# Interleaving the passes of neighbouring jobs on VectorE, and moving a minimum to GpSimd, in a fused attention and FP4 feed-forward kernel

**Trace summary.** One profiled execution on the slowest core, in us unless ns is written; L12 is line 12 of the kernel. 1 busy time (PEld: TensorE's weight loads), 2 busy tenths in 40 slices (PEclk: granted clock), 3 DMA queues, 4 the chain that ended last, 5 costly groups with the idle time before them and its releaser, 6 DMA issues.

```text
span 1970.8 us, 33673 instructions; the slowest of 8 cores (1960.8 to 1970.8 us)
## 1 busy us (share of the span) xinstructions
PE 1692.0 (86%) x9837; PEld 852.2 (43%) x10016; DVE 1532.3 (78%) x2712; ACT 791.3 (40%) x1202; POOL 643.5 (33%) x522
## 2 busy tenths in 40 slices
PE   1688888888893699899998999889999899998998
PEld 1333343433441344444444444444444444444444
DVE  7588898888972788787887778887787877887874
ACT  3355555555551233333333333333333333333332
POOL 6345455555542122232222222223222232222322
PEclk9899899999997799999999999999999999999999
DMA  9644444344327011121111211111111112111211
GB/s 206 154 117 144 135 140 133 122 150 149 101 80 199 28 47 49 44 71 53 44 49 44 68 56 44 49 44 60 60 49 48 45 59 64 45 49 44 69 45 38
DMA packets 147764, 157.51 MB, mean 80 GB/s; under 512 B 95617, under 2 KB 116097, under 8 KB 147330
## 3 DMA queue, kind: packets, MB, share of 16 engines
q1 hardware_dynamic: 140162, 146.95, 24.6%
q0 software_dynamic: 7424, 8.40, 2.9%
HBM read 124.40 MB, written 39.32 MB: 83 GB/s over the span
## 4 chain that ended last, share of the span: by engine, by line
DVE 27%; PE 24%; issue 11%; POOL 2%; SPq 2%; DMA 2%; ACT 1%; DVEq 1%; ACTq 0%; POOLq 0%
PE psG L1029 6%; PE psH L1035 6%; DVE bsc L858 6%; PE psD L1074 5%; PE psD L1119 4%; DVE hs L873 4%; DVE hs L852 3%; DVE bsc L861 3%; DVE brs L864 3%; DVE xf L873 2%; DVE hs L875 2%; SPq L769 2%; POOL xq L804 2%; DVE hs L866 1%; DVE xf L875 1%
## 5 line engine op out<-in xcount | busy, mean ns | idle before, releaser
L804 POOL TENSOR_TENSOR hq<-hs,bsc 128x512 bf16<-128x512 f32 x192 | 189.1, 985 | 782.0 <-DVE hs L875 767.1
L1029 PE MATMUL psG<-wgT,xqT 128*128 128x512 bf16 (+1 forms) x1472 | 333.3, 365 | 7.0 <-ACT hs L962 2.2
L1035 PE MATMUL psH<-wuT,xqT 128*128 128x512 bf16 (+1 forms) x1505 | 335.6, 362 | 1.6
L1074 PE MATMUL psD<-wdT,hqT 128*128 128x512 bf16 x1375 | 324.0, 380 | 1.8
L954 ACT ACTIVATE zz<-hs 128x512 bf16<-128x512 f32 x192 | 114.0, 594 | 386.8 <-DVE hs L866 386.7
L1035 PEld LDWEIGHTS psH<-wuT,xqT 128*128 128x128 bf16 x1536 | 151.0, 98 | 155.4 <-issue 1.9
L1029 PEld LDWEIGHTS psG<-wgT,xqT 128*128 128x128 bf16 x1536 | 150.2, 100 | 156.4 <-issue 14.2
L852 DVE TENSOR_TENSOR hs<-hs,psH 128x512 f32<-128x512 f32 x192 | 123.2, 642 | 109.5 <-PE psH L1035 78.8
L309 POOL TENSOR_TENSOR ws<-ws,brs 128x1024 f32<-128x1024 f32 (+1 forms) x68 | 131.2, 1930 | 180.4 <-DVE ws L403 173.0
L1074 PEld LDWEIGHTS psD<-wdT,hqT 128*128 128x128 bf16 x1408 | 131.4, 98 | 129.5 <-issue 1.3
L1119 PE MATMUL psD<-wP,xam 128*128 128x512 bf16 x512 | 154.6, 457 | 25.8 <-ACT xam L982 25.8
(11 more groups left out here) (92 smaller groups left out, 2569.3 us busy)
## 6 DMA issues: line engine op xcount, KB each, us to landing
x_sb<-x SPq DMA_DIRECT2D x32, 512.0 KB, 4.0
xf<-x SPq DMA_DIRECT2D x32, 512.0 KB, 4.4
xres<-x SPq DMA_DIRECT2D x32, 512.0 KB, 3.5
out<-xres SPq DMA_DIRECT2D x64, 256.0 KB, 2.0
ws<-wg SPq DMA_DIRECT2D x22, 512.0 KB, 3.7
ws<-wu SPq DMA_DIRECT2D x22, 512.0 KB, 3.8
ws<-wd SPq DMA_DIRECT2D x16, 512.0 KB, 4.5
xnT_d<-xnT SPq DMA_DIRECT2D x8, 1024.0 KB, 6.7
```

Of the source, the lines that this page charges most:

```text
L804: e.tensor_tensor(dst.rearrange("p (b k) -> p b k", k=16), source(n).rearrange("p (b k) -> p b k", k=16), bsc2[:, n % 4, 0:nb].unsqueeze(2 ...
L1029: mm = e.matmul(psG[m % 2][:, 0:w], xqT[:, j % 2, kc, :], wgT[:, kc, s0:s0 + w], start=(kc == 0), stop=(kc == KC - 1))
L1035: mm = e.matmul(psH[m % 2][:, 0:w], xqT[:, j % 2, kc, :], wuT[:, kc, s0:s0 + w], start=(kc == 0), stop=(kc == KC - 1))
L1074: mm = e.matmul(psD[:, 512 * h:512 * h + 512], hqT[:, m % 4, c, :], wdT[:, gk, 512 * h:512 * h + 512], start=(gk == 0), stop=(gk == DC - 1))
```

**Starting point.**

| | before |
|---|---|
| time, median of 3 | 1973.92 us (1970.63 to 2070.95) |
| the profiled execution: time / span | 1972.53 us / 1970.8 us |
| spans of the eight cores | 1960.8 to 1970.8 us |
| PE / DVE / ACT / POOL busy | 86% / 78% / 40% / 33% |
| 100 to 300 us: PE / DVE / ACT / POOL busy, of 200 | 169.41 / 169.45 / 113.27 / 102.99 us |
| 300 to 590 us, of 290 | 251.43 / 244.86 / 165.48 / 149.53 us |
| 1000 to 1900 us, of 900 | 831.38 / 715.23 / 320.98 / 229.64 us |
| granted TensorE clock, 1000 to 1900 us | 0.97 |

**Task.**

```python
xn = layernorm(x)
q, k = elu(xn @ Wq.T) + 1, elu(xn @ Wk.T) + 1      # = max(min(exp(t), 1), t + 1)
v = xn @ Wv.T
attn = (q @ (k^T v)) / max(q . sum(k), 1e-6)       # per head, 16 heads of 64
s = (attn + conv3(xn)) @ Wp.T + bp
fq(t) = FP4 grid of t / scale, times scale         # scale: max |t| of 16, / 6
h = silu(fq(xn) @ fq(wg).T) * (fq(xn) @ fq(wu).T)  # 2816 wide
out = x + s * silu(fq(h) @ fq(wd).T)
```

**Change tried.** In both phases VectorE's `front(n)` and `back(n)` become steps in which the grid passes of the job before stand between the small operations of the next. In phase 1 the exp goes straight into k_tm or qst, GpSimd takes the minimum with 1 there (`cap`), VectorE adds 1 and takes the maximum in one operation, and the matmul that added 1 goes; the turns stand behind a unit's matmuls, and GpSimd's products are issued two tasks ahead. In phase 2 ScalarE takes the absolutes of x one segment later, behind the gate, and both halves of the projection stand ahead of the turns of x.

```diff
 # phase 1, GpSimd
+                def cap(s):
+                    for _, kind, a, b in units_of(s) if s >= 0 else []:
+                        if kind != "V":
+                            n = e_index(kind, a, b)
+                            e.wait_ge(expd, n + 1)
+                            e.tensor_scalar(home(kind, a, b), home(kind, a, b), 1.0, None,
+                                            ALU.min).then_inc(capped, 1)
...
                 for s in range(NSLOT):
+                    cap(s - 1)
                     if w is not None:
-                        e.wait_ge(wback, w + 1)
-                        if w + 1 < NW:
-                            product(w + 1)
                         output(w)
+                        if w + 2 < NW:
+                            product(w + 2)
...
 # phase 1, VectorE, per slot
-                        back(w)
+                        grid_up(w)
                     if tile_of(s - 1) is not None:
                         shift(tile_of(s - 1))
                     if s:
-                        leave(s - 1)
-                    if w is not None and w + 2 < NW:
-                        front(w + 2)
-                    if tile_of(s) is not None:
-                        moments(tile_of(s))
+                        leave(s - 1, 0)
+                    if w is not None:
+                        grid_down(w)
+                    if s:
+                        leave(s - 1, 1)
+                    front(w + 3 if w is not None and w + 3 < NW else None, i)
...
-                            e.scalar_tensor_tensor(qst[:, m % 3, :], ex[:, n % 2, :], 1.0, psU[u % 4][:],
-                                                   ALU.min, ALU.max).then_inc(q_up, 1)
+                        e.wait_ge(capped, e_index(kind, a, b) + 1)
+                        e.scalar_tensor_tensor(home(kind, a, b), psU[u % 4][:], 1.0, home(kind, a, b),
+                                               ALU.add, ALU.max).then_inc(k_up if kind == "K" else q_up, 1)
...
 # phase 1, ScalarE
-                            e.activation(ex[:, n % 2, :], psU[u % 4][:], AF.Exp,
-                                         bias=less[:]).then_inc(expd, 1)
+                            if kind == "K" and a >= 2:
+                                e.wait_ge(kvacc, a - 1)
+                            if kind == "Q" and 8 * a + b >= 3:
+                                e.wait_ge(q_st[(8 * a + b) % 3], 16 * ((8 * a + b) // 3))
+                            e.activation(home(kind, a, b), psU[u % 4][:], AF.Exp).then_inc(expd, 1)
...
 # phase 1, TensorE
-                    if tile_of(s - 2) is not None:
-                        turn(("x", tile_of(s - 2)))
...
-                        if kind != "V":
-                            mm = e.matmul(psU[u % 4][:], ones[0:1, :], ones[0:1, :].unsqueeze(1).broadcast_to([1, 4, P]),
-                                          start=False, stop=True)
                         mm.then_inc(unit, 1)
-                        if u % 2 == 0 and task_of(s - 1) is not None:
+                        if u % 2 == 0 and tile_of(s - 2) is not None:
+                            turn(("x", tile_of(s - 2)))
+                        if u % 2 and task_of(s - 1) is not None:
                             turn(("w", task_of(s - 1)))
...
 # phase 2, VectorE: step(n, b, rest)
+                e.tensor_reduce(bsc2[:, n % 4, 0:nb], blk3, AX.X, ALU.max,
+                                apply_absolute_value=True).then_inc(most, 1)
+                if b is not None:
+                    grid_up(b)
+                e.wait_ge(most, n + 1)
+                e.tensor_scalar(bsc2[:, n % 4, 0:nb], bsc2[:, n % 4, 0:nb], 1.0 / 6.0, 1e-12,
+                                ALU.mult, ALU.max).then_inc(scaled, 1)
+                if b is not None:
+                    grid_down(b)
+                e.wait_ge(scaled, n + 1)
+                e.reciprocal(brs2[:, n % 2, 0:nb], bsc2[:, n % 4, 0:nb]).then_inc(recip, 1)
+                if rest is not None:
+                    attend_max(*rest)
+                e.wait_ge(recip, n + 1)
                 e.tensor_tensor(blk3, blk3, brs2[:, n % 2, 0:nb].unsqueeze(2).broadcast_to([P, nb, 16]),
                                 ALU.mult).then_inc(prod, 1)
+                if rest is not None:
+                    attend_divide(*rest)
...
-                    front(n)
-                    if k == 1 and j:
-                        attend(j - 1, 2)
-                    if k or j:
-                        back(n - 1)
+                    rest = {5: (j, 0), 0: (j - 1, 1), 1: (j - 1, 2)}.get(k)
+                    step(n, n - 1 if j or k else None, rest if j or k == 5 else None)
                     if k in (1, 2) and j + 1 < NT:
-                        front(n + 1)
-                        back(n)
+                        step(n + 1, n)
...
 # phase 2, ScalarE
                     gate(j, k)
+                    if k in (2, 3) and j + 1 < NT:
+                        absolute(job["x", j + 1, k - 2])
...
+                    absolute(job["h", j, k])
                     if k == 4 and j + 1 < NT:
                         evac_x(j + 1)
-                    absolute(job["h", j, k])
                     if k == 0 and j + 1 < NT:
                         norm(j + 1)
-                    if k in (1, 2) and j + 1 < NT:
-                        absolute(job["x", j + 1, k - 1])
...
 # phase 2, TensorE, behind segment 4
                     project(j - 1, 0)
+                    project(j - 1, 1)
                 if j + 1 < NT:
                     turn_x(j + 1)
-                if j:
-                    project(j - 1, 1)
```

More of the change, by code:

```diff
@@ L177, in build_program @@
             expd = sm1("expd")
+            capped = sm1("capped")
             v_up = sm1("v_up")
@@ L181, in build_program @@
             kvacc = sm1("kvacc")
+            parts = sm1("parts")
+            aggr = sm1("aggr")
+            wmost = sm1("wmost")
+            wscaled = sm1("wscaled")
+            wraised = sm1("wraised")
             wfront = sm1("wfront")
@@ L203, in e_index, with home @@
                 return (a // GT) * 16 + (a % GT) * 2 + b if kind == "K" else a * 16 + 8 + b
+            def home(kind, a, b):
+                if kind == "K":
+                    return k_tm[:, a % 2, 512 * b:512 * b + 512]
+                return qst[:, (8 * a + b) % 3, :]
             def bank_free(e, u):
@@ L296, in gpsimd1 @@
                 e.memset(v_tm[:, :, :, 128:130], 1.0).then_inc(made, 1)
-                e.memset(less[:], -1.0).then_inc(made, 1)
-                e.wait_ge(made, 6)
+                e.wait_ge(made, 5)
                 def deviation(i):
@@ L331, in gpsimd1 @@
                 output(LEAD - 1)
+                product(LEAD + 1)
                 for s in range(NSLOT):
@@ L346, in gpsimd1 @@
                         zero(e, g // (ST // GT) - 1)
+                cap(NSLOT - 1)
+                e.wait_ge(capped, 16 * NG)
                 e.wait_ge(wout, NW)
@@ L364, in vector1, with part @@
             def vector1(e):
-                s_ = Signal(v_seq)
-                def moments(i):
+                def part(i):
                     e.wait_ge(x_in[i % 2], 16 * (i // 2 + 1))
@@ L371, in moments, with gather, variance @@
                     for h in range(2):
[L372 to L375, removed]
+                        e.bn_stats(bn[:, i % 2, h, :], x_sb[:, i % 2, 512 * h:512 * h + 512]
+                                   ).then_inc(parts, 1)
+                def gather(i):
+                    e.wait_ge(parts, 2 * i + 2)
+                    e.bn_aggr(mv[:, i % 2, :], bn[:, i % 2].rearrange("p a b -> p (a b)")
+                              ).then_inc(aggr, 1)
+                def variance(i):
+                    e.wait_ge(aggr, i + 1)
                     e.tensor_scalar(mv[:, i % 2, 1:2], mv[:, i % 2, 1:2], EPS, None,
@@ L382, in shift, with front, grid_up @@
                                            ALU.mult, ALU.mult).then_inc(xst, 1)
[L384 to L397, removed]
+                def front(w, i=None):
+                    if i is not None:
+                        part(i)
+                    if w is not None:
+                        sw = tasks[w][3]
+                        nb = sw // 16
+                        e.wait_ge(w_in[w % 4], 16 * (w // 4 + 1))
+                        e.tensor_reduce(bsc[:, w % 4, 0:nb],
+                                        ws[:, w % 4, 0:sw].rearrange("p (b k) -> p b k", k=16),
+                                        AX.X, ALU.max, apply_absolute_value=True).then_inc(wmost, 1)
+                    if i is not None:
+                        gather(i)
+                    if w is not None:
+                        e.wait_ge(wmost, w + 1)
+                        e.tensor_scalar(bsc[:, w % 4, 0:nb], bsc[:, w % 4, 0:nb], 1.0 / 6.0, 1e-12,
+                                        ALU.mult, ALU.max).then_inc(wscaled, 1)
+                    if i is not None:
+                        variance(i)
```

(156 more changed lines are left out.)

13 lines of the change are left out of this document (1 added, 12 removed).

**After the run.** The kernel now needs 9.5% more time.

| | before | after |
|---|---|---|
| median | 1972.56 us | 2159.01 us |
| ratio after to before | | 1.095 (95% interval 1.093 to 1.097) |
| profiled execution: span | 1970.8 us | 2157.9 us |
| PE / DVE / ACT / POOL busy, us | 1692.0 / 1532.3 / 791.3 / 643.5 | 1715.4 / 1632.4 / 771.1 / 844.6 |
| first copy of xqT (start of the work of phase 2) | 619.1 us | 718.4 us |

What follows compares the result with a forecast made beforehand. The prediction took TensorE to bound the kernel from 600 us on, in 32 tiles of about 41 us. It summed 1974 - 83 (phase 2) - 25 (phase 1) = 1866 us, range 1805 to 1935.

Steps and rivals of the forecast that it cites:

- Interleaving fills VectorE's gaps: Phase 2, VectorE: passes of the job before fill most gaps, 0.5 us a job, 4 us a tile; 2.6 taken, 83 us.
- the two gaps it read from rows: Phase 2, VectorE's chain: 19.5 us stand before the reduction and 16.3 us before the small scaling; interleaving fills most.
- the small scaling's 301 ns against 0.18 us where GpSimd rests: Phase 2, VectorE: the small scaling takes 301 ns on average, 0.18 us where GpSimd rests; part of the late work.
- ScalarE's gate follows its absolute of the job before: Phase 2: that absolute waits for VectorE's last operation, so VectorE may wait up to 1.6 us, some 3 us a tile.
- The second half projection covers the wait before the turns (transposes) of xq alone: Phase 2, TensorE: 2.1 us of projection move ahead of the transposes and cover only their wait, 2.04 us per tile.
- 128 matmuls go from phase 1: First 590 us, TensorE: 128 matmuls go, estimated 0.22 us each, 28 us, though they show 390 ns.
- The shorter wait before the turns of xn: First 590 us: part of the 32.6 us wait before the turns of xn goes; no separate size given.
- GpSimd's minimum lengthens the path to a free bank: Phase 1: the minimum lengthens that path and holds query buffers longer, where VectorE already waited 15.6 us; no separate price.
- a net gain of 25 us: Phase 1: net of the matmuls' 28 us, part of the xn wait, and the minimum's cost in path and buffers.
- The rival that was named: Query buffers held through GpSimd throttle query turns, gate stalls eat the interleaving: 2020 us; chances same 0.14, slower 0.07.

**Why the prediction was wrong.**

It forecast 1866 us, 83 us gained in phase 2 and 25 us in phase 1, and the kernel took 2159 us. Both phases lost instead, 88 us in phase 2 and 99 us in phase 1, and each loss has one main cause:

- **Phase 2, 88 us: VectorE's product runs beside GpSimd's output and is held until that ends.** Both read SBUF, the product with two inputs. Beside GpSimd it takes 1.44 us instead of 0.69 us; up to 0.75 us more in each of eight jobs are up to 6 us a tile, and the overlap cost 186 / 32 = 5.8 us a tile. That is more than phase 2 lost by the whole change, as it also ate what the rest of the change gained. With the product ahead of the pass that releases GpSimd, the changed kernel fell from 2159.0 to 1973.1 us. With VectorE's order left alone and GpSimd made to wait for the product, it fell to 1985.8 us. The second run shows that the overlap is the cause, not the product's place.
- **Phase 1, 99 us: GpSimd's minimum.** It takes 1.48 us (median) for 128x512, stands between the exp and VectorE's release of the bank, and shares GpSimd with 3.86 us of product and output a task. VectorE sat idle 99 of 490 us for it. With it left out, phase 1 ended 98 us earlier, where it ended before the change. How much of this is the minimum's own length, and how much its turn in GpSimd's queue, no run separates.

Step by step:

*Interleaving fills VectorE's gaps, an estimated 0.5 us a job, 4 us a tile; less 3 us of gate stalls; net 2.6 us a tile, 83 us.* This step failed: it priced only what left the chain, and put nothing for what the new order sets side by side. The product rose from 693 to 1352 ns, and phase 2 lost 88 us. Without the overlap there is a gain: with the product ahead of the pass, phase 2 is 102 us shorter than before the change, 3.1 us a tile. By the windows from 1000 to 1900 us, where TensorE is busy 831 us before and 874 us here, some 2.0 us of that are less idle time of TensorE and 1.1 us are faster matmuls, at a granted clock of 1.00 in place of 0.97. That this comes near 2.6 is in part luck: 4 less 3 is 1, and the prediction does not say what makes up the rest (the wait of 2.0 us that the projection covers may be meant); it has no term for the clock; and of the two gaps it read from rows only the one before the small scaling closed (16.3 us to nothing), not the one before the reduction (19.5 us in 22 tiles before, 21.3 us in 24 tiles here).

The sign of the failure was in a row that the prediction used: it took the small scaling's 301 ns against 0.18 us where GpSimd rests as a gain, and did not ask which VectorE operation would run beside GpSimd in its place. The small scaling did fall, to 174 ns. In the trace of before, a scaling of 16 values a partition, with one input in SBUF, lasted 1.22 us and ended 0.03 us behind GpSimd's sum, while a multiplication with PSUM that began 0.18 us behind the start of that sum took its usual 0.42 us:

```profile
1206.95 2.49 POOL L826 TENSOR_TENSOR xres<-xres,upd 128x512 f32<-128x512 f32 x2
...
1207.13 0.42 DVE L852 TENSOR_TENSOR hs<-hs,psH 128x256 f32<-128x256 f32 x1 [0.20 <-PE psH L1035]
...
1208.25 1.22 DVE L861 TENSOR_SCALAR bsc<-bsc 128x16 f32<-128x16 f32 x1
```

So both a held operation and a free one stood in the trace of before, and the product is of the kind that reads SBUF alone.

*ScalarE's gate follows its absolute of the job before, so VectorE may wait some 3 us a tile.* Right: VectorE waited 58.6 us for the gate in 20.5 tiles, 2.9 us a tile, and 64.5 us in 23.5 tiles with the product ahead of the pass, 2.7 us (before the change, 6.6 us in 22 tiles).

*The second half projection covers the wait before the turns (transposes) of xq alone.* That wait, 2.04 us, went. The price was missed: the turns of hq use the same bank, and ScalarE's copy that frees it stood behind an absolute that waits for the product. TensorE then waited 3.6 us there, and the eight matmuls behind it took 3.62 in place of 1.89 us at a granted clock of 0.50. With the turns and the copy put back alone, and the product still held, the kernel gained 36 us, to 2122.9 us. With the product no longer held and the turns left late, the wait was about 1 us a tile.

*128 matmuls go from phase 1, 28 us.* They are worth nothing that these profiles can tell: with them left out of the old phase 1, the first copy of phase 2 began at 618.6 instead of 619.1 us. They were on TensorE and not on the path. VectorE's busy time stayed (416 of 490 us, 414 before), and what TensorE saved became 13 us of longer waits before the turns, and slower matmuls at a granted clock of 0.90 in place of 0.97. The shorter wait before the turns of xn, the other gain the prediction put in phase 1, gave nothing either that shows: with the turns later, the matmuls gone and no minimum, phase 2 began at 620.3 us. What lowers the clock in that stretch, and how VectorE, GpSimd and the bank share the pacing, no run here tells apart.

*GpSimd's minimum lengthens the path to a free bank.* This was seen and given no price of its own in a net gain of 25 us; it cost 98 us. GpSimd's busy time alone would not have given that price: 16 minima of 1.48 us for 12 slots (96 slots in about 545 us before, so 68 us) are 24 us, and with the 35 us that GpSimd was already busy (253 of 490) they come to 59 of 68 us, which still fits. What had to be priced is the chain: the exp, the minimum behind whatever GpSimd is doing (a product or output of 1.93 us), then VectorE, and only then a free bank. The rival that was named, query buffers held too long together with the gate stalls, 2020 us, was not it: the waits for the stores of the queries were 15.6 us before and 20.9 us after.

**What to carry to other kernels.**

When an order changes, list for each long GpSimd operation which VectorE operation will now run beside it, and put one there that reads PSUM, or a reduction, not one with two inputs in SBUF, nor a small scaling from SBUF to SBUF, which was held too; here the order of two lines was worth 186 us. Before an operation moves to a "rested" engine, place it in that engine's queue and in the chain of the resource that it holds, here a PSUM bank, and take its time from a row or a run of its own. A saving on the busiest engine may be worth nothing where another engine is busy for as long; here TensorE was busy 421 and VectorE 414 of 490 us, and 128 matmuls less changed nothing.

**What the runs showed of the hardware.**

GpSimd's tensor_scalar (minimum with a constant) on 128x512 bf16 took 1.48 us in the median, longer than its two-input output product of 128x512 with fp32 inputs, 1.06 us. Its entry in the trace of the kernel after (min/median/max ns):

```profile
L337 POOL TENSOR_SCALAR k_tm<-k_tm x64: 1473/1484/2462, 71.0 to 671.3; 128x512 bf16<-128x512 bf16 x64
```

The Trainium skill, page "GPSIMD Engine Reference", section "4.1 Engine selection", has one-input elementwise work on GpSimd roughly at line rate and two-input work about twice as slow as on VectorE. For this operation and type the measurement differs and decides: of GpSimd's own two, the one with one input was the slower.

The holding goes by the end of GpSimd's operation: an operation of 0.69 us that starts 0.16 us behind one of 1.06 us ends 0.54 us after it. The same holds for the first grid pass, which has two SBUF inputs: with the product ahead of the second pass, one that starts 0.31 us behind GpSimd's output also ends 0.54 us after it.

```profile
1254.04 1.06 POOL L838 TENSOR_TENSOR xq<-xf,bsc 128x512 bf16<-128x512 f32 x1 [2.94 <-DVE xf L886]
1254.35 1.29 DVE L880 SCALAR_TENSOR_TENSOR hs<-zz,hs 128x512 f32<-128x512 bf16 x1
```

This pass shows up to 1799 ns where GpSimd runs two operations on end, and 1005 ns on average, against 684 ns before. The kernel was faster all the same; that a pass of the job before is less urgent than the product is the likely reason, and not tested.
